# The order of transposes, queries and products with V in the first attention of a gated cross-attention block

### What does this kernel compute?

```python
kv = jnp.concatenate([context, latents], axis=1)
q = (latents @ Wq).reshape(bsz, q_len, HEADS, HEAD_DIM).transpose(0, 2, 1, 3)
k = (kv @ Wk).reshape(bsz, kv_len, KV_HEADS, HEAD_DIM).transpose(0, 2, 1, 3)
v = (kv @ Wv).reshape(bsz, kv_len, KV_HEADS, HEAD_DIM).transpose(0, 2, 1, 3)
q = rms_norm(q, q_norm_w)
k = rms_norm(k, k_norm_w)
qg = q.reshape(bsz, KV_HEADS, groups, q_len, HEAD_DIM)
scores = jnp.einsum('bhgqd,bhkd->bhgqk', qg, k) * scale
probs = jax.nn.softmax(scores.astype(jnp.float32), axis=-1).astype(q.dtype)
out = jnp.einsum('bhgqk,bhkd->bhgqd', probs, v)
...
return out @ Wo
```

### Which lines change?

In each unit the first two groups of transposes now stand next to each other. Where the next head's queries are to be turned (units 0, 2 and 4), the first pair is chunk 0 and the queries, and a second pair is chunks 1 and 2; otherwise the first pair is chunks 0 and 1, and chunk 2 stands alone. Two of the three products with V of the unit before stand between the pair and what follows. The list `order`, ScalarE's and VectorE's programs follow; VectorE takes both maxima ahead of the low part of chunk 0 (except in unit 0), and the normalisation of the output behind it.

```diff
     for u in range(U):
+        order.append(("p", CH * u))
         if u % 2 == 0 and u // 2 + 1 < GRP:
             order.append(("q", u // 2 + 1))
-        order += [("p", CH * u + j) for j in range(CH)]
+        order += [("p", CH * u + j) for j in range(1, CH)]
...
             def attend(g):
                 for u in range(U):
+                    hi_p(g, CH * u)
                     if u % 2 == 0 and u // 2 + 1 < GRP:
                         hi_q(g, u // 2 + 1)
-                    hi_p(g, CH * u)
                     if u + 1 < U:
                         exp(g, 2 * u + 2)
...
+            def lo_p(g, c):
+                lo(g, ("p", c), ptL[:, c % NPT, :], ptH[:, c % NPT, :])
+
             def attend(g):
                 for u in range(U):
                     if u % 2 == 1:
                         reciprocals(g, u // 2)
-                    if u == 0:
-                        lo_q(g, 1)
                     if u + 1 < U:
                         maximum(g, 2 * u + 2)
+                        if u:
+                            maximum(g, 2 * u + 3)
+                    lo_p(g, CH * u)
+                    if u % 2 == 0 and u // 2 + 1 < GRP:
+                        lo_q(g, u // 2 + 1)
                     if u == 0:
-                        lo(g, ("p", 0), ptL[:, 0, :], ptH[:, 0, :])
-                    if u and u % 2 == 0 and u // 2 + 1 < GRP:
-                        lo_q(g, u // 2 + 1)
+                        maximum(g, 3)
                     if u % 2 == 1 and u >= 3:
                         normalise_o(g, (u - 3) // 2)
-                    if u + 1 < U:
-                        maximum(g, 2 * u + 3)
-                    for c in range(max(CH * u, 1), CH * u + CH):
-                        lo(g, ("p", c), ptL[:, c % NPT, :], ptH[:, c % NPT, :])
+                    for j in range(1, CH):
+                        lo_p(g, CH * u + j)
...
                 for u in range(U):
-                    if u % 2 == 0 and u // 2 + 1 < GRP:
-                        transpose_q(g, u // 2 + 1)
+                    turn_query = u % 2 == 0 and u // 2 + 1 < GRP
                     if u == 0:
                         scores(g, 1, (0,))
-                        transpose_probs(g, 0, 0)
+                    elif u + 1 < U:
+                        scores(g, u + 1)
+                    else:
+                        times_v(g, u - 1, 0)
+                    transpose_probs(g, u, 0)
+                    if turn_query:
+                        transpose_q(g, u // 2 + 1)
+                    else:
+                        transpose_probs(g, u, 1)
+                    if u == 0:
                         scores(g, 1, (1,))
                     elif u + 1 < U:
-                        scores(g, u + 1)
-                    for j in range(CH):
-                        if u == U - 1:
-                            times_v(g, u - 1, j)
-                        if u or j:
-                            transpose_probs(g, u, j)
-                        if 0 < u < U - 1:
-                            times_v(g, u - 1, j)
+                        times_v(g, u - 1, 0)
+                        times_v(g, u - 1, 1)
+                    else:
+                        times_v(g, u - 1, 1)
+                        times_v(g, u - 1, 2)
+                    if turn_query:
+                        transpose_probs(g, u, 1)
+                    transpose_probs(g, u, 2)
+                    if 0 < u < U - 1:
+                        times_v(g, u - 1, 2)
```

### What did one profiled run look like?

One profiled execution on the slowest core, in us unless ns is written; L12 is line 12 of the kernel. 1 busy time (PEld: TensorE's weight loads), 2 busy tenths in 40 slices (PEclk: granted clock), 3 DMA queues, 4 the chain that ended last, 5 costly groups with the idle time before them and its releaser, 6 DMA issues. The chain is left out here.

```text
span 976.9 us, 18799 instructions
## 1 busy us (share of the span) xinstructions
PE 943.8 (97%) x7004; PEld 826.3 (85%) x7004; DVE 636.6 (65%) x1107; ACT 479.5 (49%) x937; POOL 353.2 (36%) x256
## 2 busy tenths in 40 slices
PE   6999999999999999999999999999999998999996
PEld 4889989898998899899989989998987886777755
DVE  6776567556755764675567557656754665888856
ACT  4465336535633653464356336544624602666644
POOL 1363324423631733344245316244214721062042
PEclk9999999999999999999999999999999999999998
DMA  6021103202110320032021202200006213854001
GB/s 236 2 86 28 41 1 86 64 0 72 25 54 0 86 61 3 0 93 58 0 75 22 54 0 86 84 2 9 25 15 224 86 44 113 199 116 58 2 1 44
DMA packets 40694, 55.03 MB, mean 56 GB/s; under 512 B 8656, under 2 KB 20560, under 8 KB 40656
## 3 DMA queue, kind: packets, MB, share of 16 engines
q1 hardware_dynamic: 40080, 54.49, 20.3%
q10 hardware_dynamic: 576, 0.00, 0.0%
HBM read 50.22 MB, written 4.26 MB: 56 GB/s over the span
## 5 line engine op out<-in xcount | busy, mean ns | idle before, releaser
L480 DVE TENSOR_TENSOR ptL<-tbank,ptH 128x512 fp32r<-128x512 f32 x192 | 132.2, 689 | 69.6 <-ACT ptH L322 67.0
L322 ACT ACTIVATE ptH<-tbank 128x512 fp32r<-128x512 f32 x192 | 115.8, 603 | 111.4 <-PE tbank L618 111.1
L618 PE MATMUL tbank<-ident,probs 128*128 128x128 f32 x860 | 131.5, 275 | 3.0 <-DVE ptL L480 2.7
L493 DVE TENSOR_REDUCE negmax<-score 128x1 f32<-128x768 f32 x128 | 120.4, 950 | 9.6 <-PE score L80 9.2
L343 ACT ACTIVATE probs<-score,negmax 128x768 f32<-128x768 f32 x128 | 115.7, 904 | 15.1 <-DVE negmax L493 14.9
L78 PE MATMUL obank<-ptH,vH 128*128 128x256 f32 x384 | 121.4, 316 | 0.0
L230 POOL TENSOR_TENSOR rnorm<-sumsq,neg_half 128x2 f32<-128x2 f32 (+1 forms) x80 | 71.6, 898 | 120.9 <-DVE sumsq L453 120.9
L451 DVE TENSOR_REDUCE sumsq<-probs 128x2 f32<-128x256 f32 (+1 forms) x80 | 42.0, 525 | 106.3 <-ACT probs L317 65.6
L80 PE MATMUL obank<-ptH,vL 128*128 128x256 f32 x384 | 108.7, 283 | 0.0
L618 PEld LDWEIGHTS tbank<-ident,probs 128*128 128x128 f32 x860 | 96.9, 140 | 13.5 <-DVE ptL L480 9.6
L79 PE MATMUL obank<-ptL,vH 128*128 128x256 f32 x384 | 108.2, 282 | 0.0
(11 more groups left out here) (282 smaller groups left out, 2254.9 us busy)
## 6 DMA issues: line engine op xcount, KB each, us to landing
wqo_stage<-in_wq SPq DMA_DIRECT2D x9, 1024.0 KB, 5.7
wqo_stage<-in_wo SPq DMA_DIRECT2D x8, 1024.0 KB, 7.1
factors<-r_scratch SPq DMA_DIRECT2D x32, 256.0 KB, 4.0
wkv_stage<-in_wkv SPq DMA_DIRECT2D x9, 512.0 KB, 6.5
a_qS<-q_scratch SPq DMA_DIRECT2D x24, 128.0 KB, 5.4
ctx_stage<-in_ctxT SPq DMA_DIRECT2D x2, 1024.0 KB, 7.1
kS<-k_scratch SPq DMA_DIRECT2D x32, 64.0 KB, 2.8
q_scratch<-qpart SPq DMA_DIRECT2D x16, 128.0 KB, 1.9
```

Source lines behind the costliest of these rows:

```text
L322: act.activation(out, tbank[c % 2][:], ACT.Copy, scale=scale).then_inc(t_hi, 1)
L480: i = dve.tensor_tensor(out, tbank[c % 2][:], f32(hi), ALU.subtract)
L493: dve.tensor_reduce(negmax[:, m:m + 1], score[m % 2][:, 0:SKV], AX.X, ALU.max, negate=True).then_inc(s_max, 1)
L618: i = pe.transpose(tbank[c % 2][:, n * P:(n + 1) * P], block_in, S.ident[:])
```

### What were the times without the change?

| | |
|---|---|
| median of three runs | 980.94 us |
| profiled execution | 978.86 us, span 976.9 us |
| TensorE matmul (PE) busy | 943.8 us, 97% |
| TensorE weight load (PEld) busy | 826.3 us, 85% |
| VectorE (DVE) busy | 636.6 us, 65% |
| ScalarE (ACT) busy | 479.5 us, 49% |
| GpSimd (POOL) busy | 353.2 us, 36% |
| granted TensorE clock | 0.997 of full speed |

### What was expected?

TensorE was taken to bound the kernel, busy 97% of the span, with short waits for the two transpose banks. The terms -1.6 - 6.5 + 5.6 = -2.5 us gave 978.4 us, range 971 to 985 us.

### Did it help?

About level: a run takes 0.35% less time than it did.

The changed kernel takes 976.63 us (median of seven runs, 975.84 to 977.28); the kernel before takes 979.96 us beside it (978.89 to 984.62). The ratio is 0.9965 with a 95% interval of 0.9951 to 0.9979, so it is faster by 2 to 5 us. The profiled execution took 977.17 us, with a span of 975.2 us.

A forecast was written before the change was run, and what follows sets the result against it.

The forecast's parts named there:

- a join of two groups saves about 0.02 us: TensorE, neighbouring groups of transposes in the loop: each join saves about 0.02 us, 80 joins 1.6 us.
- 1.4 us of products stand between the second and the third chunk, so the wait goes: Late odd units on TensorE: four product blocks of 0.35 us before the third chunk remove its 0.33 us bank wait.
- 0.8 us a turn over three units, 6.5 us in all: Third chunk's waits for a transpose bank: their removal gains about 0.8 us a turn over three units, 6.5 us.
- 0.7 us a turn lost in units 0, 4 and 6, 5.6 us: New second pair in units 0, 4 and 6 waits for VectorE to free a bank: 0.7 us a turn, 5.6 us.
- every turned pair is held by 0.4 us more, 987 us: Evacuations behind both maxima on VectorE hold 24 turned pairs 0.4 us each, ending at 987 us; chance of slower 0.23.

### Why was the prediction right, and where a step was not?

The forecast was 978.4 us, 2.5 us faster than the 980.94 us then known; measured were 976.63 us against 979.96, 3.3 us faster. The direction and about the size hold, but that the sum came so near is in part luck. Its terms were 1.6 us gained by joins, 6.5 gained by waits that go and 5.6 lost by new waits; what the starts show is about 0, 5.7 and 2.4. Two gains were put too high and the loss too high by more.

**What made the kernel faster.** The main cause is the place of one operation on VectorE, the normalisation of the output. In the later odd units (3 and 5 of each turn) the kernel before took the normalisation of the output (1.09 us) and the second maximum (0.95 us) ahead of the low part that frees a transpose bank, and the third chunk's transposes waited 0.33 us for it. With only the normalisation put behind that low part, and TensorE's order left as it was, the kernel took 976.25 us against 980.46, ratio 0.9962 (0.9949 to 0.9976), against 0.9965 (0.9951 to 0.9979) for the whole change. With everything of the change except that the normalisation stood ahead of the second maximum again, it took 990.41 us, ratio 1.0117 (1.0096 to 1.0138). So its place is worth 4 us in the old order of TensorE and 14 us in the new one.

The Trainium skill, "TensorE: Matmul & The Clock Gate", section on the architectural detail of the array, says that VectorE's queue is strictly first in, first out. The trace agrees: the high part was ready at 247.69 us, and the low part began at 248.36, behind two operations that did not need it.

**The step "a join of two groups saves about 0.02 us".** Small was right, a saving was not: the 1.6 us of this term are about 0. Eight transposes and two products take 2.31 us joined and 2.30 us apart (0.35, 0.80, 0.35 and 0.80). Joined pairs in units 1, 3 and 5 of the kernel before gave a ratio of 1.0014 (0.9993 to 1.0034), 88.87 us a turn instead of 88.85.

**The step "1.4 us of products stand between the second and the third chunk, so the wait goes".** This reason was wrong. The product that used to stand between the first and second chunk has only moved behind the second; the third is due 2.3 us after the first either way. With the joined order, and the normalisation ahead of the second maximum as before, the third chunk waited 0.79 us, more than the 0.33 us before. The other half of the same step, the normalisation behind the low part, is what ends this wait. Moved by itself it shortened unit 3 by 0.21 and unit 5 by 0.36 us. In unit 3 the queries' transposes then waited 0.17 us for the low part of chunk 1; in the joined order the scores stand there, and unit 3 gains 0.36 us.

**The step "0.8 us a turn over three units, 6.5 us in all".** It was too high. Units 3 and 5 gained 0.36 and 0.35 us, 0.71 us a turn, 5.7 us over eight turns. Unit 1 has no normalisation in it and kept its wait of about 0.15 us.

**The step "0.7 us a turn lost in units 0, 4 and 6, 5.6 us".** It was too high, and partly in the wrong places. Unit 6 turns no queries and has no second pair. Units 2 and 4 lose nothing (6.02 and 6.03 us before, 5.98 and 6.01 after). Unit 0 loses 0.10 us by the mechanism that was named, its second pair waits for the low part of chunk 0; and unit 7, which the sum did not have, 0.20 us: its second chunk now follows the first at once and finds its bank full until unit 6's last low part is taken. With the old order in unit 7 alone the turn took 88.10 us instead of 88.31 and the kernel 975.11 us. So 0.3 us a turn are given back, 2.4 us in all. Units 3 and 5 less these two give 0.41 us a turn, 3.3 us over eight. The whole turn is 0.54 us shorter, as units 1, 2 and 4 have 0.08 us less between them and the rest of the turn 0.05; that would be 4.3 us over eight, and the medians lie 3.3 us apart. Where the difference stays is not shown.

**The rival "every turned pair is held by 0.4 us more, 987 us".** This didn't come (by its own terms, 24 pairs of 0.4 us on top of 978.4, it would be 988 us). VectorE takes both maxima first in units 2 and 4, and these units are still no longer than before. Of units 0, 2 and 4 only unit 0 is longer, by 0.10 us, and that is so with the normalisation put back too (6.77, 6.00 and 6.00 us). That kernel did lose, with 90.00 us a turn against 88.85 and 990.41 us in all, but at another place, the third chunk of units 3 and 5. The joined order brings the last low part of a query-turning unit closer to the next unit's transposes: VectorE began the first maximum 0.36 us ahead of them instead of 0.85. Joins in the odd units alone left the wait at 0.33 us, so it isn't the pair there that lengthens it. The chain is read from the traces; no run put back the order of the query-turning units alone.

### What carries over to other kernels?

When a matmul group waits for a buffer to be read out, look first at what stands ahead of the read-out in that engine's queue, and move what nobody waits for behind it: here one moved operation gave as much as the whole change, 976.25 us against 976.63. Reordering the waiting engine helps only if it lengthens the distance to the group that waits; count that distance in starts before and after. And a change that touches two engines should be run in halves, since one half can be worth nothing, or cost 10 us without the other.

### What did the runs show of the hardware that I had not expected?

- Changing between transposes and products costs next to nothing. Eight 128x128 transposes in a row take 0.79 us to the start of the next product, four take 0.35, and the first product after either has about 0.09 us more (0.37 us of length instead of 0.28), so that four cost 0.44 us and eight 0.88.
- Busy matmul time is no sign of progress. It rose by 1.1 us while the kernel gained 3.3. The Trainium skill, "Perfetto Trace Analysis", section on identifying the most-contended engine, warns that matmul busy share is no good measure of how close a kernel is to its roofline, because matmuls are pipelined. The two profiles here show as little of the change: 97% in both.
- In the first turn TensorE's granted clock fell to 0.50, the level of 1.2 GHz, for 6.8 us in the execution profiled after and for 3.4 us in the one with only the normalisation moved. TensorE had been idle for 1.77 us up to 48.82, and the fall came within a second idle stretch, of 1.49 us up to 50.97. The profile of the kernel before has 1.77 and 1.06 us there and no fall, and the kernel with only the normalisation moved has the same TensorE program as that one and a fall. Six of the seven profiles have one; whether other executions of the kernel before have it too is not shown. At the lower clock eight transposes up to the next product took 1.56 us instead of 0.79. The spans of the two profiles differ by 1.7 us where the medians differ by 3.3, so one pair of profiles would have understated the change; the steady turns, 88.85 and 88.31 us, are the better measure.
